# Recurrence phase in units of one 512-token channel chunk, first product on GpSimd, layer-two weights parked in DRAM

### What is the reference?

```python
def ffn(x):                      # bitlinear twice, weights quantised to -1, 0, 1
    h = bitlinear(x, w1, b1)     # 1024 -> 4096, activations quantised to 8 bits
    h = gelu(h)
    return bitlinear(h, w2, b2)  # 4096 -> 1024

def recurrence(x):
    r = sigmoid(x @ Wa.T + ba)
    i = sigmoid(x @ Wx.T + bx)
    a = exp(-8 * softplus(-Lam) * r)
    b = sqrt(1 - a * a) * (i * x)
    # along the 4096 tokens of a sequence, in each channel:
    h[t] = a[t] * h[t-1] + b[t]
    return h

x = x + 0.5 * ffn(layernorm(x))
x = x + recurrence(layernorm(x))
x = x + 0.5 * ffn(layernorm(x))
```

### What was edited?

The recurrence phase works in 128 units, each of them one chunk of 128 channels for 512 tokens, where it had 32 tiles of 256 tokens. Every engine walks the same list of unit numbers, each stage at an offset of its own. The tiles `ar`, `br`, `sq` and the residual `xr` become rings of units; the scan writes over its own input in `br`, and its first value is read from the unit eight earlier. The gates' PSUM tile grows from 512 to 1,024 columns and there are two where there were three. The product (tanh + 1) * x moves from one VectorE instruction to two GpSimd instructions. ScalarE does four units' tanh, exp and square and then four square roots. Normalisation writes in place, so the residual is loaded a second time from DRAM. The larger buffers take the place of the layer-two weights: these are written to DRAM during the first feed-forward phase (8 transfers of 512 KB) and read back in 4 transfers of 1 MB when the last phase begins.

```diff
+    w2s = nc.dram_tensor("w2s", [128, 8 * D], F32, kind="Internal").ap()
...
-        w2T = sb("w2T", [128, 32 * D], F8)
...
+                            if ph_i == 0 and 1 <= j <= 8:
+                                q.dma_start(w2s[:, (j - 1) * 1024:j * 1024],
+                                            w2T[:, (j - 1) * 4096:j * 4096].bitcast(F32)
+                                            ).then_inc(s_w2s, 16)
...
+                        if ph_i == 1:
+                            stores_before(s)
+                            for g in range(4):
+                                s.dma_start(w2T[:, g * 8 * D:(g + 1) * 8 * D].bitcast(F32),
+                                            w2s[:, g * 2 * D:(g + 1) * 2 * D]
+                                            ).then_inc(s_w2l[g], 16)
...
+                            if J == NT:
+                                t.wait_ge(s_w2l[g], 16)
...
-        TW = 256
-        NT2 = NTOK // TW
+        TW = 512
+        NU = 8 * (NTOK // TW)
+        NR = NTOK // 128
         PERSEQ = S_seq // TW
-        s_gld = [sem(f"s_gld{i}") for i in range(4)]
-        s_gst = [sem(f"s_gst{i}") for i in range(4)]
+        NXG, NXR, NA, NB, NSQ = 7, 6, 6, 14, 5
+        s_gld = [sem(f"s_gld{i}") for i in range(NXG)]
...
-                xg = [psb(f"_xg{i}", [128, 2 * D]) for i in range(4)]
-                xn = [psb(f"_xn{i}", [128, D]) for i in range(2)]
+                xg = [psb(f"_xg{i}", [128, D]) for i in range(NXG)]
+                xr = [psb(f"_xr{i}", [128, 512]) for i in range(NXR)]
                 xnT = [psb(f"_xnT{i}", [128, 8 * TW]) for i in range(2)]
                 xnB = [psb(f"_xnB{i}", [128, 8 * TW], BF16) for i in range(2)]
-                ar = [psb(f"_ar{i}", [128, 8 * TW]) for i in range(2)]
-                bi = [psb(f"_bi{i}", [128, 8 * TW]) for i in range(2)]
-                sq = psb("_sq", [128, 8 * TW])
+                ar = [psb(f"_ar{i}", [128, TW]) for i in range(NA)]
+                br = [psb(f"_br{i}", [128, TW]) for i in range(NB)]
+                sq = [psb(f"_sq{i}", [128, TW]) for i in range(NSQ)]
                 bnb = psb("_bnb", [128, 12])
-                cols = [psb(f"_col{i}", [128, 8]) for i in range(4)]
+                cols = [psb(f"_col{i}", [128, 4]) for i in range(4)]
                 pg = [ph.enter_context(nc.psum_tensor(f"g2_pg{i}", [128, 2 * TW], F32))
-                      for i in range(3)]
+                      for i in range(2)]
...
+                        def tr_in(n):
+                            T, h, m = n // 8, n % 8 // 4, n % 4
+                            if T >= 2 and m == 0:
+                                v.wait_ge(s_bp, 2 * (8 * (T - 2) + 4 * h + 4))
+                                v.wait_ge(s_xnB, 2 * (T - 2) + h + 1)
+                            v.wait_ge(s_ti, n + 1)
+                            dst = xnT[T % 2][:].rearrange("p (c w) -> p c w", c=8)
+                            v.tensor_copy(dst[:, h * 4:h * 4 + 4, m * 128:(m + 1) * 128],
+                                          pti[n % 2][:].rearrange("p (c w) -> p c w", c=4)
+                                          ).then_inc(s_xnT, 1)
+
+                        def mul(u):
+                            b = br[u % NB]
+                            v.wait_ge(s_bp, 2 * u + 2)
+                            v.wait_ge(s_root, u + 1)
+                            v.tensor_mul(b[:], b[:], sq[u % NSQ][:]).then_inc(s_b, 1)
+
+                        def scan(u):
+                            b = br[u % NB]
+                            v.wait_ge(s_b, u + 1)
+                            v.wait_ge(s_dec, u + 1)
+                            init = 0.0
+                            if u // 8 % PERSEQ != 0:
+                                v.wait_ge(s_scan, u - 7)
+                                init = br[(u - 8) % NB][:, TW - 1:TW]
+                            v.tensor_tensor_scan(b[:], ar[u % NA][:], b[:], init,
+                                                 op0=ALU.mult, op1=ALU.add).then_inc(s_scan, 1)
+
+                        def tr_out(n):
+                            x = xr[n % NXR]
+                            v.wait_ge(s_grl[n % NXR], 16 * (n // NXR + 1))
+                            v.wait_ge(s_to, n + 1)
+                            v.tensor_tensor(x[:], pto[n % 2][:], x[:],
+                                            op=ALU.add).then_inc(s_add, 1)
+
+                        for u in UNITS:
+                            row = (u + 17) // 2
+                            if unit(u - 6):
+                                mul(u - 6)
+                            if unit(u + 10):
+                                tr_in(u + 10)
+                            if u % 2 == 1 and 0 <= row < NR:
+                                stats(row)
+                            if unit(u - 6):
+                                scan(u - 6)
+                            if u % 2 == 1 and 0 <= row < NR:
+                                aggregate(row)
+                            if unit(u - 11):
+                                tr_out(u - 11)
+                            if u % 2 == 0 and 0 <= row - 1 < NR:
+                                norm(row - 1)
 
...
+                        def to_bf16(T, h):
+                            s.wait_ge(s_xnT, 8 * T + 4 * h + 4)
+                            if T >= 2:
+                                s.wait_ge(s_pg, 8 * (T - 2) + 8)
+                            sl = slice(h * 4 * TW, (h + 1) * 4 * TW)
+                            s.copy(xnB[T % 2][:, sl], xnT[T % 2][:, sl]).then_inc(s_xnB, 1)
+
+                        def gates(u):
+                            c = u % 8
+                            s.wait_ge(s_pg, u + 1)
+                            if u >= NA:
+                                s.wait_ge(s_scan, u - NA + 1)
+                            s.activation(ar[u % NA][:], pg[u % 2][:, 0:TW], AF.Tanh, scale=0.5,
+                                         bias=ba_h[:, c:c + 1]).then_inc(s_rec, 1)
+                            if u >= NB:
+                                s.wait_ge(s_to, 4 * ((u - NB) // 4) + 4)
+                            s.activation(br[u % NB][:], pg[u % 2][:, TW:2 * TW], AF.Tanh,
+                                         scale=0.5, bias=bx_h[:, c:c + 1]).then_inc(s_gate, 1)
+
+                        def decay(u):
+                            cf = coef_h[:, u % 8:u % 8 + 1]
+                            s.wait_ge(s_rec, u + 1)
+                            s.activation(ar[u % NA][:], ar[u % NA][:], AF.Exp, scale=cf,
+                                         bias=cf).then_inc(s_dec, 1)
+
+                        def square(u):
+                            s.wait_ge(s_dec, u + 1)
+                            if u >= NSQ:
+                                s.wait_ge(s_b, u - NSQ + 1)
+                            s.activation(sq[u % NSQ][:], ar[u % NA][:], AF.Square
+                                         ).then_inc(s_sqr, 1)
+
+                        def root(u):
+                            s.wait_ge(s_sqr, u + 1)
+                            s.activation(sq[u % NSQ][:], sq[u % NSQ][:], AF.Sqrt, scale=-0.25,
                                          bias=0.25).then_inc(s_root, 1)
 
-                        to_bf16(0)
-                        for t in range(NT2):
-                            gates(t)
-                            decay(t)
-                            if t + 1 < NT2:
-                                to_bf16(t + 1)
-                            root(t)
+                        to_bf16(0, 0)
+                        to_bf16(0, 1)
+                        for g in range(NU // 4):
+                            for i in range(4):
+                                u = 4 * g + i
+                                gates(u)
+                                if i >= 1:
+                                    square(u - 1)
+                                decay(u)
+                                if i == 1 and 8 * (g // 2 + 1) < NU:
+                                    to_bf16(g // 2 + 1, g % 2)
+                            square(4 * g + 3)
+                            for i in range(4):
+                                root(4 * g + i)
 
...
+                        def b_start(u):
+                            b = br[u % NB]
+                            g.wait_ge(s_xnT, 8 * (u // 8) + 8)
+                            g.wait_ge(s_gate, u + 1)
+                            g.tensor_tensor(b[:], b[:], x_of(u), op=ALU.mult).then_inc(s_bp, 1)
+                            g.wait_ge(s_bp, 2 * u + 1)
+                            g.tensor_tensor(b[:], b[:], x_of(u), op=ALU.add).then_inc(s_bp, 1)
+
+                        for u in UNITS:
+                            if unit(u - 2):
+                                b_start(u - 2)
+                            if u % 2 == 1 and 0 <= (u + 17) // 2 < NR:
+                                rstd((u + 17) // 2)
+
...
+                        def gates(u):
+                            T, c = u // 8, u % 8
```

(195 more changed lines are left out.)

60 lines of the change are left out of this document (3 added, 57 removed).

### What did one profiled run look like?

One profiled execution on the slowest core, in us unless ns is written; L12 is line 12 of the kernel. 1 busy time (PEld: TensorE's weight loads), 2 busy tenths in 40 slices (PEclk: granted clock), 3 DMA queues, 4 the chain that ended last, 5 costly groups with the idle time before them and its releaser, 6 DMA issues.

```text
span 4707.7 us, 68331 instructions; the slowest of 8 cores (4698.2 to 4707.7 us)
## 1 busy us (share of the span) xinstructions
PE 4309.8 (92%) x22663; PEld 2240.6 (48%) x22663; DVE 3244.4 (69%) x4654; ACT 1877.3 (40%) x2214; POOL 1039.9 (22%) x1414
## 2 busy tenths in 40 slices
PE   3579999999999999978888885999999999999999
PEld 2434444444444444446666663444444444444444
DVE  5757766776677667737777775776677667766775
ACT  3333333333333333327777774333333333333332
POOL 0022222222222222200000001222222222222221
PEclk8789999999999999989998997999999999999999
DMA  7634333433343434322222222433443334333342
GB/s 247 183 80 94 84 81 86 94 83 81 89 91 83 81 92 88 79 67 90 81 81 90 90 81 72 89 85 81 86 95 83 81 87 93 83 81 90 90 84 67
DMA packets 745195, 429.26 MB, mean 91 GB/s; under 512 B 682744, under 2 KB 682896, under 8 KB 744592
## 3 DMA queue, kind: packets, MB, share of 16 engines
q1 hardware_dynamic: 744848, 424.89, 36.8%
HBM read 156.35 MB, written 100.66 MB: 55 GB/s over the span
## 4 chain that ended last, share of the span: by engine, by line
PE 86%; DVE 3%; ACT 2%; issue 2%; DMA 1%; DVEq 0%; ACTq 0%; SPq 0%; POOL 0%; POOLq 0%
PE f_po L707 38%; PE f_pm L694 37%; PE g_pg L954 10%; DVE g_xnT L825 1%; DVE g_xg L857 1%; ACT g_xnB L880 1%; PE g_to L969 1%; PE g_ti L941 0%; ACT g_sq L906 0%; DMA f_xb<-L_attn_x 0%; DMA f_xb<-xs 0%; ACT L908 0%; DMA f_q1T<-f_q 0%; ACT g_ar L898 0%; DMA f_q2T<-f_q 0%
## 5 line engine op out<-in xcount | busy, mean ns | idle before, releaser
L694 PE MATMUL f_pm<-w1T,f_q1T 128*128 128x512 fp8e4 x8192 | 1795.4, 380 | 60.6 <-DMA f_q1T<-f_q 59.9
L707 PE MATMUL f_po<-w2T,f_q2T 128*128 128x512 fp8e4 x8192 | 1794.7, 380 | 12.4 <-DMA f_q2T<-f_q 12.4
L600 ACT ACTIVATE f_h<-f_h 128x1024 f32<-128x1024 f32 x512 | 539.1, 1053 | 2238.1 <-DVE f_h L513 2238.1
L694 PEld LDWEIGHTS f_pm<-w1T,f_q1T 128*128 128x128 f16 x8192 | 803.4, 98 | 1031.9 <-issue 71.0
L707 PEld LDWEIGHTS f_po<-w2T,f_q2T 128*128 128x128 f16 x8192 | 802.0, 98 | 984.4 <-issue 21.0
L513 DVE SCALAR_TENSOR_TENSOR f_h<-f_pm,f_col,f_b1c 128x1024 f32<-128x1024 f32 x512 | 654.1, 1277 | 314.8 <-PE f_pm L694 314.8
L520 DVE TENSOR_REDUCE f_col<-f_h 128x1 f32<-128x1024 f32 x512 | 621.8, 1214 | 18.3 <-ACT f_h L600 1.4
L637 POOL TENSOR_TENSOR f_xb<-f_xb,f_b2c 128x1024 f32<-128x1024 f32 x128 | 301.8, 2358 | 1456.1 <-DVE f_xc L483 1456.1
L555 DVE SCALAR_TENSOR_TENSOR f_xb<-f_po,f_col,f_xb 128x1024 f32<-128x1024 f32 x128 | 164.3, 1283 | 631.3 <-PE f_po L707 631.3
L608 ACT ACTIVATE f_sqj<-f_h 128x2048 bf16<-128x2048 f32 x256 | 486.9, 1902 | 19.6 <-ACT f_h L600 0.9
L954 PE MATMUL g_pg<-g_xnB,waT 128*128 128x256 bf16 x2048 | 300.6, 296 | 106.2 <-ACT g_xnB L880 102.6
(11 more groups left out here) (85 smaller groups left out, 2971.4 us busy)
## 6 DMA issues: line engine op xcount, KB each, us to landing
p_ring<-L_ffn_w SPq DMA_DIRECT2D x80, 512.0 KB, 6.5
f_xb<-L_attn_x SPq DMA_DIRECT2D x64, 512.0 KB, 4.6
xs<-f_xb SPq DMA_DIRECT2D x64, 512.0 KB, 3.2
g_xg<-xs SPq DMA_DIRECT2D x32, 1024.0 KB, 5.1
xs<-g_xg SPq DMA_DIRECT2D x32, 1024.0 KB, 4.5
f_xb<-xs SPq DMA_DIRECT2D x64, 512.0 KB, 4.5
y<-f_xb SPq DMA_DIRECT2D x64, 512.0 KB, 3.2
f_q2T<-f_q SPq DMA_TRANSPOSE x512, 4.0
```

The source lines that it names most:

```text
L600: s.activation(hg[:, sl], hg[:, sl], AF.Gelu).then_inc(s_gelu, 1)
L694: a = t.matmul(pm[i][:, hf * 512:(hf + 1) * 512], q1T[J % 2][:, k * 128:(k + 1) * 128], w1T[:, o:o + 512], start=(k == 0), stop=(k == 7))
L707: a = t.matmul(po[:, n * 512:(n + 1) * 512], q2T[:, fc * 128:(fc + 1) * 128], w2T[:, fc * D + n * 512:fc * D + (n + 1) * 512], start=(fc = ...
```

### How fast was the old version?

| what | value |
|---|---|
| runs timed | 5046.36 us median of 3, 4709.29 to 5099.36 |
| profiled execution, its own time | 4709.23 us |
| profiled execution, span | 4707.7 us |
| PE, DVE, ACT, POOL busy, share of the span | 92%, 69%, 40%, 22% |
| recurrence phase, 2200 to 2800 us: PE, DVE, ACT, POOL busy | 490.1, 470.4, 454.5, 37.2 us of 600 |
| the same stretch: granted TensorE clock | 0.91 |
| feed-forward phases, 300 to 2050 us: PE busy, granted clock | 1743.1 us of 1750, 1.00 |

### What was predicted before the run?

It took TensorE (4.64 us a unit), ScalarE (4.3) and VectorE (4.1) as close, expecting 5.0 us a unit; 4709 - 783 + 640 + 20 (12 fill and drain, 8 reading back) = 4586 us, range 4530 to 4670 us.

### Faster or slower?

Faster: a run takes 2.5% less time than it did.

The changed kernel takes 4589.35 us (median of 4 runs, 4588.77 to 4715.73). Against the kernel before, the ratio is 0.9746, with a 95% interval of 0.9718 to 0.9774: 2.5% faster. Now and then a run of any of these kernels is some per cent longer, with a lower granted clock on one die; the ratios leave such runs out, so the base is not the median of the kernel before (5046.36 us at first, 4877.82 us with one run more) but its undisturbed runs of 4708 to 4709 us.

What follows compares the result with a forecast made beforehand.

Steps and rivals of the forecast that it cites:

- The total, 4586 us: Whole kernel: 4709 - 783 + 640 + 20 = 4586 us; faster by over 2% had a chance of 0.67.
- 640 us for 128 units at 5.0 us: Recurrence phase: 128 units at 5.0 us each, 640 us in place of 783 us.
- 12 us for longer filling and draining: Ends of the recurrence phase: a deeper pipeline fills and drains some 12 us longer.
- 8 us for reading the weights back: Start of the last phase: reading back 4 MB of weights delays it by some 8 us.
- the writes to DRAM hide in the first phase: First feed-forward phase: writing the weights to DRAM hides there, with no time added for it.
- VectorE at 4.1 us a unit: Recurrence phase: from 4.8 us, VectorE loses the product, 0.57 us, and about 0.2 us of scan cost: near 4.1 us.
- a GpSimd that isn't the limit: Recurrence phase: GpSimd gets two passes of 512 elements, 2.4 us a unit, and isn't the limit.
- TensorE highest, with 4.64 us a unit: Recurrence phase: 16 matmuls of 512 columns and 8 transposes cost TensorE 4.64 us a unit at full clock.
- the allowance of 0.36 us: Recurrence phase: jitter, the burst of four roots and a clock a little under full bring the unit to 5.0 us.
- The prediction's other outcome: Recurrence phase: GpSimd's products and VectorE's operands slow each other; 6.2 us a unit, 794 us, kernel near 4740 us; no separate chance.
- 0.146 us for a gate matmul of 256 columns before against 0.219 us for one of 512: TensorE's gates in the recurrence phase: 0.146 us per 256-column matmul before, 0.219 us per 512-column matmul after.
- VectorE's work became cheaper too: VectorE's scans in the recurrence phase: about 0.2 us a unit of their fixed cost saved.

### Why the time came out as predicted, and one step of it did not

**The main cause.** The recurrence phase became 141 us shorter with its stages overlapping in small units, each one chunk of 128 channels for 512 tokens, and it would have become about 57 us shorter still had the first product, (tanh + 1) * x, stayed on VectorE. With units and rings but that product kept on VectorE the kernel took 4531.6 us (ratio to before 0.9615); moving the product to GpSimd brings it to 4589.4 us (0.9746). That this move costs time, and why, is shown by runs; that the gain is the overlap is what is left when the move, the parking of the weights in DRAM and the wider matmuls are ruled out, as no run takes away the overlap alone.

**The total, 4586 us.** It measured 4589.35 us. The terms: 640 us for 128 units at 5.0 us (measured 640.8); 12 us for longer filling and draining (filling +11.1; draining no longer, as from the last gate matmul to the first matmul of the last phase it is 52.2 us with the parking taken out and 52.9 in the kernel before); 8 us for reading the weights back (9.6 us there; the whole kernel is 12.7 us shorter with all parking taken out). That the writes to DRAM hide in the first phase holds nearly: that phase is 2.7 us longer with them and 1.3 us longer without.

**What failed: VectorE at 4.1 us a unit, with a GpSimd that isn't the limit.** The prediction gave GpSimd 2.4 us and VectorE near 4.1 us a unit (its terms give 4.0) as if the two ran side by side, and had TensorE as the dearest of the engines. Instead VectorE was the full engine, busy 436 of 450 us, 4.85 us a unit, while TensorE was busy 88%. A GpSimd product and a VectorE instruction with two SBUF inputs took turns: a scan that takes 1.27 us alone took 2.22 us when a GpSimd product was running, the second product, the one with the square root, went from 0.68 to 1.75 us, and the normalisation from 0.81 to 1.12 us. GpSimd suffers too, 1.55 to 1.70 us an instruction instead of 1.26. With the first product left out of the kernel altogether VectorE was busy 399 of 450 us at 4.36 us a unit, 3.87 us; the move saved VectorE an instruction of 0.60 us and cost it 4.85 - 3.87 = 0.98 us of blocking. That no wait for GpSimd's result is behind it was shown by leaving the product out and letting GpSimd do the same amount of work on two tiles of its own, for which nobody waits: 4590.7 us, against 4506.8 us with that work taken out. Where those instructions read one tile twice, and so took 1.03 us and not 1.26, the kernel took 4553.2 us.

The Trainium skill, "SBUF — State Buffer", section "Who interferes with whom", says that a VectorE instruction with two SBUF inputs contends with a GpSimd instruction that reads SBUF, and one with at most one SBUF input outside the two-port modes doesn't. The trace agrees: second product 0.68 to 1.75 us, scan 1.27 to 2.22, while statistics (678 ns), the copy out of PSUM (681 ns) and the add out of PSUM (647 ns) kept their time. The normalisation has one SBUF input and was stretched all the same; whether it ran in such a mode no run here shows. The page "Perfetto Trace Analysis" of the Trainium skill, section "Optimizing Scalar/DVE Operations", warns that moving work between these two "might not help"; here it cost 58 us.

**Why the sum came out nonetheless: by luck.** It set TensorE highest, with 4.64 us a unit, and added 0.36 us for jitter, the burst of square roots and a clock a little under full. Neither of the two was so. With the product left out TensorE ran 99% busy at full clock with 4.36 us a unit: the 4.64 us came from busy times of rows, in which instructions in flight together are counted in both rows. And GpSimd's work on tiles that nobody waits for, alone, made the phase 83 us longer (558.7 to 641.9 us), 0.65 us a unit: the whole distance from 4.36 to 5.0 us. TensorE's cost set 0.28 us too high and the allowance of 0.36 us happened to be, together, as large as the cost that was not seen. The prediction's other outcome did name that GpSimd and VectorE would slow each other, with 6.2 us a unit and a kernel of 4740 us; that mechanism is what happened, at 5.0 us.

**Where the 141 us came from.** The prediction set 0.146 us for a gate matmul of 256 columns before against 0.219 us for one of 512, which reads as if the wider matmul were the gain. With the gate matmuls of the changed kernel cut back to 256 columns the kernel took 4586.5 us, no longer than with 512, and TensorE was busy 402 of 450 us instead of 397. The 0.146 us held two other things. One is the way of counting: the end of each group of eight is in flight with the start of the next, which belongs to another row. From start to start the 128 gate matmuls of a tile took 15.87 us in the kernel before, 0.124 us each. The other is a lower clock. Here the gates of a tile began after TensorE had been idle 3.09 us for the cast; the stretch of the first 48 matmuls had a granted clock of 0.76, the one of the others 1.00:

```profile
2503.20:2510.20 7.00, 6.99 (x48) 5.47 (x48) 5.02 (x6) 6.88 (x7) 1.15 (x3) 0.76 0.44 151
2510.30:2519.20 8.90, 8.85 (x82) 7.98 (x83) 7.34 (x11) 4.71 (x12) 0.00 (x0) 1.00 0.01 2
```

```profile
2503.21 1.10 PE L954 MATMUL g_pg<-g_xnB,waT 128*128 128x256 bf16 x8 [3.09 <-ACT g_xnB L880]
...
2504.10 1.91 PE L954 MATMUL g_pg<-g_xnB,wxT 128*128 128x256 bf16 x8
...
2505.81 1.84 PE L954 MATMUL g_pg<-g_xnB,waT 128*128 128x256 bf16 x8
...
2507.49 1.04 PE L954 MATMUL g_pg<-g_xnB,wxT 128*128 128x256 bf16 x8
...
2508.36 1.04 PE L954 MATMUL g_pg<-g_xnB,waT 128*128 128x256 bf16 x8
```

From 2504.10 to 2507.49 us sixteen matmuls took 0.21 us each, from start to start, which is the lower clock of 1.2 GHz, and the eight from 2507.49 us on took 0.109 us each, which is 2.4 GHz. In each of the 32 tiles 13 to 28 of the 128 gate matmuls came at the slow rate.

So overlap pays twice: less idle time of TensorE, and a higher clock. TensorE's wait for the cast, 62.5 us from 2250 to 2750 us before, is not among the waits of the changed kernel from 2250 to 2700 us. From 2200 to 2650 us TensorE was idle 18% of the time before, 12% in the changed kernel and 1% in the kernel without the first product; the granted clock was 0.92, 0.94 and 1.00, and of the gate matmuls 14%, 4% and none came at the slow rate. An estimate from these shares and the 6.11 and 5.01 us a unit: TensorE's idle time fell by about 68 us over the phase and its busy time by about 73 us, of which the clock is a part. This books the 141 us and doesn't show what each cause would give by itself; that wasn't tried. VectorE's work became cheaper too, which the prediction had for the scans: with the product kept on VectorE it was busy 438 of 450 us, 4.44 us a unit, against 4.80 us before, of which one scan of 512 elements (1.27 us) in place of two of 256 (0.73 us each) gives 0.19 us. Without it the 4.56 us of that kernel could not have been reached.

### What carries over to other kernels?

Before work is moved from VectorE to GpSimd, list which VectorE instructions beside it read two SBUF tiles or, like this normalisation, turn out stretched; where these meet GpSimd's, the two engines' times add instead of overlapping. Here an instruction of 0.60 us was worth keeping on VectorE: moved to GpSimd it cost 58 us of 4531.6. A rise of a VectorE row's mean against another row of the same size (1211 ns for the second product, 681 ns for a copy of as many elements) is the sign, and the timeline around one long instance gives the partner. And when a forecast total comes out, check which engine is full: the sum may be right with the wrong limit. Here it had TensorE highest, which was busy 88%, while VectorE was busy 97%.

### What did the runs show of the hardware?

- A GpSimd tensor_tensor of 128x512 f32 took 1.26 us with two different input tiles and 1.03 us with one tile as both inputs, when no VectorE instruction met it.
- A blocked instruction waits for what is left of the other and then takes most of its own time: after GpSimd's instruction had ended, a scan of 1.27 us still took 1.08 us, a second product of 0.68 us 0.53 us, a normalisation of 0.81 us 0.57 us. A scan that met a GpSimd product of 1.27 us took 2.22 us, one that met an instruction of 1.03 us took 1.98 us.
- In the changed kernel, 512 bf16 columns in two matmuls of 256 kept TensorE busy 1% longer than in one: 402.07 against 397.37 us of 450.
- TensorE's time went below the sum of the rows: 16 matmuls of 512 columns and 8 transposes took 4.36 us a unit with TensorE 99% busy, where busy time divided by count, added up from the rows of the kernel before, gave 4.64 us.
